# Causal attention: the mask is added by VectorE in PSUM and no longer by a product on TensorE

**Profiler page.** How to read it: one execution, slowest core, us unless ns; L and a number is a source line. 1 busy time by engine, 2 the same in 40 slices (tenths; PEclk the granted TensorE clock), 3 DMA queues, 4 the chain that set the end, 5 groups by cost and what they waited for, 6 DMA issues and landing times. The chain is left out here.

```text
span 1976.6 us, 32958 instructions
## 1 busy us (share of the span) xinstructions
PE 1681.8 (85%) x10810; PEld 1030.6 (52%) x10810; DVE 1460.3 (74%) x2143; ACT 1144.0 (58%) x1973; POOL 1012.0 (51%) x870
## 2 busy tenths in 40 slices
PE   6999999999467777777598888988875999899997
PEld 5877787787235555643133333433332666644443
DVE  3666666566598987356199999999995999666665
ACT  3555555555378887647465566656641677444444
POOL 1222232223257776636276777677763666423433
PEclk9999999999668877779699999999997999899999
DMA  4000000000000000000021221022101000000000
GB/s 149 12 12 16 16 11 16 11 11 12 15 4 13 9 8 12 12 11 33 37 93 53 86 91 69 27 86 91 70 27 48 27 30 25 17 1 11 11 5 16
DMA packets 30951, 64.32 MB, mean 33 GB/s; under 512 B 5319, under 2 KB 18068, under 8 KB 26644
## 3 DMA queue, kind: packets, MB, share of 16 engines
q1 hardware_dynamic: 30868, 63.26, 8.8%
HBM read 48.30 MB, written 2.36 MB: 26 GB/s over the span
## 5 line engine op out<-in xcount | busy, mean ns | idle before, releaser
L1785 POOL TENSOR_TENSOR m_state<-m_state,m_c_wide 128x512 f32<-128x512 f32 x256 | 335.5, 1336 | 135.3 <-DVE m_state L2052 135.3
L241 POOL TENSOR_TENSOR probs<-probs,row_inv 128x512 f32<-128x512 f32 x128 | 133.7, 1045 | 344.3 <-DVE row_inv L449 344.3
L2052 DVE TENSOR_TENSOR_SCAN m_state<-m_decay,psum 128x1024 f32<-128x1024 f32 x128 | 292.5, 2285 | 10.8
L1867 PE MATMUL psum<-m_state,w_ident 128*128 128x512 f32 x512 | 255.9, 621 | 9.8 <-POOL m_state L1785 9.1
L1980 ACT ACTIVATE m_decay<-m_delta,m_minus_a 128x508 f32<-128x508 f32 x256 | 166.8, 710 | 114.6 <-DVE m_state L2052 77.8
L677 POOL TENSOR_TENSOR s_probs<-s_probs,s_row_inv 128x1232 f32<-128x1232 f32 x64 | 143.9, 2248 | 106.1 <-DVE s_row_inv L1034 105.9
L796 PE MATMUL psum<-w_ident,s_probs 128*77 128x128 f32 x1024 | 172.1, 312 | 23.8 <-POOL s_probs L677 13.6
L929 ACT ACTIVATE s_probsT<-psum 77x512 f32<-77x512 f32 x256 | 143.7, 589 | 58.4 <-PE psum L796 57.4
L796 PEld LDWEIGHTS psum<-w_ident,s_probs 128*77 128x77 f32 x1024 | 131.1, 168 | 77.2 <-issue 34.4
L438 DVE TENSOR_REDUCE row_max<-psum 128x4 f32<-128x512 f32 x128 | 87.7, 685 | 107.0 <-PE psum L287 106.8
L382 ACT ACTIVATE probs<-probs 128x512 f32<-128x512 f32 x128 | 81.1, 634 | 144.8 <-DVE probs L440 144.8
(11 more groups left out here) (267 smaller groups left out, 3890.8 us busy)
## 6 DMA issues: line engine op xcount, KB each, us to landing
m_c_wide<-m_c_scratch SPq DMA_DIRECT2D x32, 1024.0 KB, 6.3
x_all<-ys SPq DMA_DIRECT2D x40, 256.0 KB, 2.3
ctxTs<-in_ctxT SPq DMA_DIRECT2D x16, 154.0 KB, 2.2
xTs<-in_xT SPq DMA_DIRECT2D x8, 256.0 KB, 2.7
xs<-in_x SPq DMA_DIRECT2D x8, 256.0 KB, 2.7
s_xT<-xT_all SPq DMA_DIRECT2D x8, 256.0 KB, 2.5
out<-ys SPq DMA_DIRECT2D x8, 256.0 KB, 2.3
w_f_w<-in_f_w SPq DMA_DIRECT2D x3, 512.0 KB
```

The source lines that it names most:

```text
L241: pool.tensor_tensor(probs[:, q % 4, :, :], probs[:, q % 4, :, :], row_inv[:, q % 4, :].unsqueeze(2).broadcast_to([P, 4, P]), ALU.mult).th ...
L1785: pool.tensor_tensor(state[:, k % R, i, :], state[:, k % R, i, :], c_wide[:, k // 2 * 2 + i, :], ALU.mult)\
L1867: last = pe.matmul(sum_bank[k % 2][:, :], c.w["ident"][:, :], state[:, k % R, i, :], start=False, stop=(k // 2 == NS // 2 - 1 and i == 1))
L2052: dve.tensor_tensor_scan(state[:, k % R, :, :].rearrange("p i c -> p (i c)"), decay[:, k % RD, :, :].rearrange("p i c -> p (i c)"), drive_ ...
```

**Starting point.**

| what | value |
|---|---|
| median of 3 runs | 1983.91 us |
| profiled execution, its own time | 1978.41 us |
| profiled execution, span | 1976.6 us |
| window 200 to 250 us: TensorE busy | 49.53 of 50 us |
| same window: VectorE, ScalarE, GpSimd busy | 33.41, 28.81, 14.63 us |
| same window: granted clock of TensorE | 1.00 |
| start of the scores of six steps in a row (us) | 199.14, 205.64, 213.85, 220.34, 228.55, 235.53 |
| VectorE's residual and variance, once a group | 212.72 to 215.14 us |
| VectorE's scaling of the normed rows, once a group | 1.84 us |

**Computes.**

```python
def _L0_attn_ref(x, w_q, w_k, w_v, w_o):
    q = jnp.einsum('bsd,hqd->bhsq', x, w_q)
    k = jnp.einsum('bsd,hqd->bhsq', x, w_k)
    v = jnp.einsum('bsd,hvd->bhsv', x, w_v)
    scores = jnp.einsum('bhsq,bhtq->bhst', q, k)
    causal = jnp.triu(jnp.ones((s, s), dtype=bool), k=1)
    masked = jnp.where(causal, -jnp.inf, scores)
    weights = jax.nn.softmax(masked / jnp.sqrt(jnp.float32(dq)), axis=-1)
    out = jnp.einsum('bhst,bhtv->bhsv', weights, v)
    cat = out.transpose(0, 2, 1, 3).reshape(b, s, -1)
    return jnp.einsum('bsf,df->bsd', cat, w_o)

x = _layernorm(x + _L0_attn_ref(x, ...), axis=-1)   # then five more blocks
```

**Change tried.** The two products of the identity with the mask, which opened the accumulation in each score bank, are left out. Each product of scores now starts and stops its own region of the bank. VectorE adds the mask, one 128 x 128 tile in float32 read for each of the four heads of a bank, to the bank in place, drains, and goes on with the row maximum as before. The signal that the group's columns of x are used moves from the mask product to the first product of scores in the same step. The copy of the mask in bfloat16 is still made, once.

```diff
                 pe.wait_ge(scores_shifted, g * (2 * S) + (2 * s + 3))
-                for half in range(2):
-                    mask = pe.matmul(score_bank[half][:, :], c.ident16[:, :], c.causal16[:, :], start=True, stop=False)
-                if s == 2 * (G - 1):
-                    mask.then_inc(c.xTs_used, 1)
                 for m in range(4):
                     for half in range(2):
                         rows, hp = slice(64 * half, 64 * half + 64), 4 * (s % 2) + m
                         last = pe.matmul(score_bank[half][:, m * P:(m + 1) * P], qT[rows, r, hp, :], kT[rows, r, hp, :],
-                                         start=False, stop=(m == 3))
+                                         start=True, stop=True)
+                        if s == 2 * (G - 1) and m == 0 and half == 0:
+                            last.then_inc(c.xTs_used, 1)
                 last.then_inc(scores_done, 1)
...
                 src = score_bank[half][:, :].rearrange("p (m t) -> p m t", m=4)
+                dve.tensor_tensor(src, src, c.w["causal"][:, :].unsqueeze(1).broadcast_to([P, 4, P]), ALU.add)
+                dve.drain()
                 dve.tensor_reduce(row_max[:, half, :], src, X, ALU.max)
```

**Predicted.** TensorE looked like the bound, with the VectorE and ScalarE chain ending nearly together with it in each step. 1984 + 7 (even steps) + 12 (tails) = 2003, lowered to 2000 us for gaps; range 1984 to 2013.

**Effect.** The edit cost 1.2% of the run time.

The kernel with the change takes 2007.11 us (median of 4 runs, 2004.42 to 2010.19) against 1983.08 us for the kernel before. The ratio is 1.0118, with a 95% interval of 1.0104 to 1.0133: slower by 24 us. The profiled execution took 2006.34 us, with a span of 2004.6 us.

A forecast was written before the change was run, and what follows sets the result against it.

The forecast's parts named there:

- TensorE looks like the bound, but the chain of VectorE and ScalarE ends together with it: In each step: TensorE is busy 49.5 of 50 us, yet products with v start 0.06 us after ScalarE's copy ends.
- An even step gets 0.23 us longer, an odd one stays as it is: Plain steps: +0.76 - 0.53 = +0.23 us if even, +0.54 - 0.53 if odd; 32 x 0.23 = 7 us.
- The two steps with a tail on VectorE lose a further 0.7 and 1.0 us: Residual-tail steps of a group: VectorE falls behind, delaying the next exponential as much; 12 us over 7 groups.
- Nothing much changes in the first steps and at the end, and some of the lag is taken up by gaps: First steps and before the last group's end: little change; gaps may absorb tail lag, so 2003 became 2000 us.
- The rival: TensorE's own work held products with v; most of 34 us gained, tails return 12, about 1962 us; faster 0.16.

**Why the prediction was right, and where its sum was short.**

**The main cause.** VectorE's added pass makes the first exponential of each step start 0.78 us later. ScalarE works in a fixed order, and its copies of the turned probabilities stand behind that exponential; TensorE's products with v wait for them. In an even step they start 0.77 us later, more than the 0.53 us of TensorE that the mask products had taken. In an odd step they start 0.49 us later, and the two nearly cancel. In the two steps of a group that follow VectorE's extra work (the residual with its variance, and the scaling of the normed rows), VectorE begins late besides. The number that shows it: adding the mask on VectorE for the second bank only, off that chain, gave 1978.1 us; doing the same for the first bank only gave 2013.33 us, with the same number of passes and products on every engine. And with the whole change kept but the first exponential moved behind the copies, the kernel took 1977.07 us against 2007.11.

**TensorE looks like the bound, but the chain of VectorE and ScalarE ends together with it.** Right. TensorE was busy 49.5 of 50 us before, and still a delay ahead of it went straight into the step, since the copy ended 0.06 us before the products with v began.

**An even step gets 0.23 us longer, an odd one stays as it is.** Right: 6.50 to 6.73 us, and 8.21 to 8.27. With mask products and adds both present the adds cost 0.77 and 0.50 us in the two kinds of step, where the prediction took 0.76 and 0.54 for the delay.

**The two steps with a tail on VectorE lose a further 0.7 and 1.0 us.** Right in sum, with some luck. Their spacings grew by 0.71 and 1.16 us; without the 0.23 of a plain even step that is 1.64 us a group, against 1.7. The mechanism is as foretold: VectorE begins its passes 0.47 and 1.11 us late in these two steps. But the two sizes were estimates with no sum behind them, and the first was too large and the second too small. A full group came out 2.48 us longer (59.88 to 62.36), where the terms of the prediction make 2.6.

**Nothing much changes in the first steps and at the end, and some of the lag is taken up by gaps: these steps failed.** The sum stood at 2003 us and was brought down to 2000; the kernel took 2007. Little of the lag was taken up: six middle groups lost 14.84 us, where the prediction's terms make 15.7. The start and the first group lost 2.55 us. There TensorE had no other work to fill with and waited 2.50 us for VectorE, against 0.95 before, and three batches of products behind that wait ran partly at TensorE's lower clock (1.64, 1.06 and 1.84 us, against 1.16, 0.60 and 1.06 before). Between the last scores and the last residual 4.62 us were lost. Of those, 3.95 us are the sum of what five batches of products took longer at TensorE's lower clock (1.45, 2.08, 1.91, 1.97 and 2.08 us, against 1.09, 1.16, 1.04, 1.09 and 1.16 before); the trace shows this, and no run isolated it. Other traces (in the last section) show that the clock can fall at this place without the longer chain, so these 3.95 us are not a fixed part of the change's price.

**The rival: the chain has slack, and most of 34 us is won, about 1962 us.** It had no slack. But the price was also too large: even with no mask anywhere the kernel took 1968.41 us, 15 us less than before. A plain step wins 0.42 to 0.48 us and not 0.53, and the tails on VectorE take nearly all of it in two steps of eight.

**What to carry to other kernels.**

When work moves from the busiest engine to one with idle time, ask where it stands in the other engines' order: 0.7 us ahead of the first instruction that a whole queue waits on in each step costs more than the same 0.7 us one bank later (2013 against 1978 us here). An engine that is busy 99% of the time can still be paced by a chain, if the last copy that it needs ends just as it gets to it. If such a chain gets longer, first look whether the queue in the middle can be reordered, so that what the busy engine waits for doesn't stand behind what the chain delays.

**What the hardware showed that was not expected.**

**The clock fell in the thinned-out end of the block, and behind a longer wait at its start.** At the end, these are the windows of the kernel before and after (us; each engine's busy time and instructions; then the granted clock, the share of DMA, GB/s):

```profile
490.00:495.00 5.00, 3.10 (x34) 2.62 (x32) 4.29 (x8) 2.72 (x5) 1.16 (x2) 1.00 0.00 0
495.00:500.00 5.00, 3.54 (x35) 3.06 (x36) 0.00 (x0) 1.68 (x3) 0.88 (x1) 1.00 0.00 0
```

```profile
505.00:510.00 5.00, 3.15 (x43) 2.74 (x43) 4.67 (x8) 2.83 (x5) 0.44 (x1) 1.00 0.00 0
510.00:515.00 5.00, 3.00 (x36) 2.64 (x34) 4.51 (x9) 1.78 (x4) 1.59 (x2) 0.99 0.00 0
515.00:520.00 5.00, 4.31 (x24) 3.77 (x20) 1.31 (x4) 1.60 (x3) 2.04 (x2) 0.50 0.01 3
```

The first column of busy time is TensorE's. Without projections to fill the last steps, it waits before the products with v: 1.23 us twice in the kernel before, 1.85 and 2.00 us after. In the kernel after, the granted clock goes from 1.00 to 0.50 (from 2.4 to 1.2 GHz) behind the second of these waits, and the block's last products run at half speed:

```profile
508.19 1.09 PE L310 MATMUL psum<-probsT,v 128*64 128x128 f32 x16 [1.85 <-ACT probsT L388]
...
514.34 1.45 PE L310 MATMUL psum<-probsT,v 128*64 128x128 f32 x16 [2.00 <-ACT probsT L388]
516.48 2.08 PE L321 MATMUL psum<-w_a_wo,heads_outT 128*128 128x128 f32 x8 [0.69 <-ACT heads_outT L394]
```

It would be easy to read this as a second price of the longer chain, but at the block's end other traces don't bear that out. With the add on the second bank only, the waits are 1.23 us, as in the kernel before, and yet the clock fell ahead of the block's end (the window, and two batches of its timeline):

```profile
487.00:492.00 5.00, 3.07 (x27) 2.76 (x27) 3.13 (x7) 2.48 (x5) 2.08 (x2) 0.84 0.02 5
```

```profile
488.31 1.09 PE L311 MATMUL psum<-probsT,v 128*64 128x128 f32 x16 [1.23 <-ACT probsT L389]
490.10 1.84 PE L322 MATMUL psum<-w_a_wo,heads_outT 128*128 128x128 f32 x8 [0.70 <-ACT heads_outT L395]
```

With the new order on ScalarE, TensorE was busy for only 2.61 and 3.39 us of 5 in the same part of the block, and the clock stayed at 1.00. With mask products and both adds, the waits were 2.00 and 2.01 us, and only two batches were slow (2.07 and 1.74 us). From the last scores to the last residual these three traces take 13.37, 13.26 and 14.20 us, against 11.91 before and 16.53 after. So the clock can fall in this thinned-out end with or without the longer chain; what decides when it falls stays open.

At the block's start the traces do agree. TensorE waited 0.95 us ahead of the second scores (or the mask products that open them) in the kernel before, in the one with no mask and in the one with passes behind the row sums, and the products behind that wait ran at the full clock. In the five kernels with an add on VectorE, this wait was 2.05 to 2.73 us, and batches of products behind it were slower in all five. In the kernel after, 0.50 was granted from 31 to 33 us:

```profile
31.00:33.00 2.00, 2.00 (x11) 2.00 (x11) 1.93 (x3) 0.56 (x2) 0.54 (x1) 0.50 0.11 17
```

There a longer wait did cost a second time, by the 1.72 us that three batches took longer.

The page "TensorE: Matmul & The Clock Gate" of the Trainium skill, in its section "HAM oscillation — how this bites in real kernels", describes waits for a DMA between bursts of products that bring TensorE back to the lower clock. The waits here are shorter, and for VectorE and ScalarE. The trace of the kernel after agrees in that the lower clock came behind waits: 0.50 granted from 31 to 33 us, behind one of 2.50 us, and from 515 us on, behind one of 2.00 us.

**VectorE and GpSimd slowed each other.** In the run with the extra passes, a VectorE sum of two SBUF tiles took between 659 and 1373 ns, 1149 in the median, and GpSimd's division beside it 1.40 us against 1.04 where it ran without such a pass. The mask add itself has one operand in PSUM; it took 694 ns, and GpSimd's mean was 1039 ns, against 1047 in the kernel before. The page "SBUF — State Buffer" of the Trainium skill, in "Who interferes with whom", says that a VectorE instruction with two SBUF inputs contends with a GpSimd instruction that reads SBUF, and that one with at most one SBUF input, outside the modes that use two ports, does not. Both cases agree with that rule: 1.40 against 1.04 us with two SBUF inputs, and no slower division beside the mask add.
